# Batch 0 in three product passes, and a deferred "difference" pass for the first three batches

**Profiler page.** How to read it: one execution, slowest core, us unless ns; L and a number is a source line. 1 busy time by engine, 2 the same in 40 slices (tenths; PEclk the granted TensorE clock), 3 DMA queues, 4 the chain that set the end, 5 groups by cost and what they waited for, 6 DMA issues and landing times.

```text
span 265.8 us, 3988 instructions; the slowest of 8 cores (263.9 to 265.8 us)
## 1 busy us (share of the span) xinstructions
PE 218.7 (82%) x1016; PEld 146.1 (55%) x1016; DVE 208.4 (78%) x464; ACT 154.1 (58%) x214; POOL 147.5 (56%) x90
## 2 busy tenths in 40 slices
PE   0007779988898656999779998999999999999994
PEld 0003245545554222356345666888878878888883
DVE  1589899989998888883996698899987286865945
ACT  2018888989998986932045657892266163744400
POOL 4007777767876775998930129000079854565552
PEclk9999999999999999599999999999999999999999
DMA  6999999999999999999700700000012432331412
GB/s 173 308 318 362 334 348 343 287 315 350 335 341 348 327 276 337 325 349 322 240 3 1 239 0 2 0 2 2 0 39 79 160 118 76 122 121 42 149 48 79
DMA packets 17078, 50.65 MB, mean 191 GB/s; under 512 B 1824, under 2 KB 3744, under 8 KB 16928
## 3 DMA queue, kind: packets, MB, share of 16 engines
q1 hardware_dynamic: 17056, 50.40, 57.5%
HBM read 46.20 MB, written 4.19 MB: 190 GB/s over the span
## 4 chain that ended last, share of the span: by engine, by line
PE 33%; DMA 27%; DVE 15%; issue 9%; SPq 5%; POOL 5%; ACT 4%; DVEq 1%; ACTq 0%; POOLq 0%
DMA stream<-x 26%; PE ps L1157 16%; PE ps L1074 5%; PE ps L991 5%; SPq L369 5%; ACT stream L490 3%; DVE w_diff L833 3%; POOL xres L470 2%; DVE h_digits L868 2%; DMA xres<-x 2%; PE ps L1051 1%; DVE masked L811 1%; DVE w_low L827 1%; POOL total L467 1%; PE ps L1104 1%
## 5 line engine op out<-in xcount | busy, mean ns | idle before, releaser
L690 DVE BATCH_NORM_STATS2 stats<-stream 128x6 f32<-128x512 f32 x128 | 84.9, 678 | 17.6 <-DMA stream<-x 17.1
L428 POOL TENSOR_TENSOR node_sums<-node_sums,stream 128x1024 f32<-128x1024 f32 x26 | 61.4, 2362 | 20.2 <-ACT stream L490 19.3
L991 PE MATMUL ps<-stream,ident_r 128*128 128x512 f32 x112 | 56.7, 636 | 15.6 <-ACT stream L490 15.6
L490 ACT ACTIVATE stream<-stream,shift,rstd 128x1024 f32<-128x1024 f32 x54 | 63.9, 1231 | 9.1 <-DVE shift L680 8.0
L991 PEld LDWEIGHTS ps<-stream,ident_r 128*128 128x128 f32 x112 | 20.2, 198 | 46.5 <-issue 46.3
L467 POOL TENSOR_TENSOR total<-total,columns 128x512 f32<-128x512 f32 x13 | 19.0, 1463 | 19.3 <-DVE total L922 19.3
L991 PE MATMUL ps<-own,ident_r 128*128 128x512 f32 x16 | 10.0, 774 | 22.4 <-ACT own L490 22.2
L1157 PE MATMUL ps<-w_high,h_digits 128*128 128x512 f32 x112 | 27.5, 389 | 0.0
L1157 PE MATMUL ps<-w_diff,h_digits 128*128 128x512 f32 x112 | 27.5, 389 | 0.0
L1157 PE MATMUL ps<-w_low,h_digits 128*128 128x512 f32 x104 | 25.7, 391 | 0.3 <-DVE h_digits L868 0.2
L919 DVE TENSOR_TENSOR first<-first,ps 128x512 f32<-128x512 f32 x13 | 8.9, 683 | 19.4 <-POOL xres L470 10.2
(11 more groups left out here) (123 smaller groups left out, 367.3 us busy)
## 6 DMA issues: line engine op xcount, KB each, us to landing
stream<-x SPq DMA_DIRECT2D x64, 512.0 KB, 16.1
xres<-x SPq DMA_DIRECT2D x8, 512.0 KB, 4.3
out<-xres SPq DMA_DIRECT2D x15, 256.0 KB, 2.1
thresholds<-edges SPq DMA_DIRECT2D x2, 896.0 KB, 20.6
thresholds<-edges SPq DMA_DIRECT2D x2, 768.0 KB, 22.0
thresholds<-edges SPq DMA_DIRECT2D x2, 640.0 KB, 19.8
stream<-diagonals SPq DMA_DIRECT2D x1, 1024.0 KB, 17.3
thresholds<-edges SPq DMA_DIRECT2D x2, 512.0 KB, 17.2
```

What stands on the lines that cost most here:

```text
L428: pool.tensor_tensor(hsum[:, :], hsum[:, :], h_of(p, 0), ALU.add).then_inc(s_pool_sum, 1)
L490: act.activation(h_of(p, b), xin[:, p % XPAIRS, b, :], ACT.Relu, bias=shift[:, n:n + 1], scale=rstd[:, n:n + 1]).then_inc(s_h, 1)
L690: return dve.bn_stats(stats[:, t % 2, c // 2, 6 * f:6 * f + 6], xin[:, p % XPAIRS, b, half(f)])
L991: return pe.matmul(ps[:, f, :], ident[:, :], h_of(p, b)[:, half(f)], start=p == 0, stop=True, skip_group_check=True)
```

**Starting point.**

| what | value |
| --- | --- |
| median of 3 runs | 269.45 us (268.47 to 269.74) |
| the profiled execution's own time | 267.34 us |
| its span, slowest core (core 7) | 265.8 us |
| spans of the eight cores | 263.9 to 265.8 us |
| busy in the span: PE, DVE, ACT, POOL | 82%, 78%, 58%, 56% |
| granted TensorE clock, mean by core | 0.987 to 1.000 |
| 168 to 176 us: busy PE, DVE, ACT, POOL | 7.98, 7.48, 7.20, 0.00 us of 8 |
| 176 to 186 us: the same | 10.00, 9.79, 5.26, 0.00 us of 10 |
| 186 to 196 us: the same | 9.89, 9.04, 5.25, 1.84 us of 10 |
| 196 to 204 us: the same | 8.00, 6.70, 4.92, 7.59 us of 8 |
| 204 to 244 us: the same | 39.80, 25.33, 18.44, 24.70 us of 40 |

**Computes.**

```python
h = jnp.maximum(_layernorm(x, axis=-1), 0.0)            # x: 64 x 128 x 1024
adj, struct = ...                                       # 1024 x 1024, from the mean of h and a Gumbel draw
W = adj * struct                                        # struct = common ** 2 / max_common where valid
deg = W.sum(axis=0)
dinv = jnp.where(deg > 0, deg ** (-0.5), 0.0)
Wn = dinv[:, None] * W * dinv[None, :]
xw = jnp.einsum('nbt,to->nbo', xp, weight)
out = jnp.einsum('sd,sbt->dbt', Wn, xw) + bias
x = x + out                                             # back in the order batch, t, n
```

**Patch.** Batch 0 gets the same three passes as the other batches, 48 matmuls where there were 64. TensorE's order for batches 0, 1 and 2 becomes: high(0), the first half of low(0), high(1), the second half of low(0), low(1), high(2), low(2), and then the difference passes diff(0), diff(1), diff(2). Because the banks don't hold nine pairs of sums, ScalarE copies the sums of each high pass to SBUF (`keep_high`), VectorE adds those of the low pass to them (`add_low`), and takes off those of the difference pass (`take_diff`). Batch 1's `scaled_h` is scaled, cut and split in four pieces, between the steps of batch 0. A pass may start when the banks it writes have been read and its digits are there: diff(1) waits for `add_low(1)` and `whole_diff_h(1)`, diff(2) for `take_diff(0)` and `whole_diff_h(2)`. GpSimd's first weighing follows the first `take_diff`.

```diff
...
+        DEFERRED = 3
+        HIGH_BANKS, LOW_BANKS, DIFF_BANKS = ((0, 2), (7, 6), (0, 2)), ((1, 3), (4, 5), (1, 3)), ((7, 6), (4, 5), (7, 6))
+        PASSES = ((0, "high"), (1, "high"), (0, "low"), (1, "low"), (2, "high"), (2, "low"), (0, "diff"), (1, "diff"),
+                  (2, "diff"))
+
+        def pass_count(n, kind, f):
+            return 2 * PASSES.index((n, kind)) + f + 1
+
         def product_count(g, place):
 
-            if g < 4:
-                return g + 1 if g < 2 else 2 + 2 * place + g - 1
-            return 2 + 3 * (g - 2) + place + 1
-
-        def batch_done(n):
-            return s_prod, 2 + 6 * n
+            return 2 * len(PASSES) + 3 * (g - 2 * DEFERRED) + place + 1
+
+        def pass_done(n, kind):
+
+            return s_prod, pass_count(n, kind, 1) if n < DEFERRED else product_count(2 * n + 1, 2)
+
+        def high_count(n):
+            return PIECES * (n + 1) if n < 2 else 2 * PIECES + n - 1
+
+        def low_count(n):
+            return 2 * (n + 1) if n < 2 else n + 3
+
+        def sums_of(n, f):
+
+            return (whole_sums[:, half(f)], total[:, f, :], first[:, f, :])[n]
...
+            def scale_piece(p):
+                scale_h(1, range(PIECE * p, PIECE * (p + 1)))
+
+            def high_piece(p):
+                act.wait_ge(s_cut, PIECES + p + 1)
+                high_h(1, piece(p))
+
+            def whole_high_h(n):
+                act.wait_ge(s_cut, high_count(n))
+                high_h(n)
+
+            def keep_high(n):
+
+                for f in range(2):
+                    act.wait_ge(s_prod, pass_count(n, "high", f))
+                    act.activation(sums_of(n, f), ps[:, HIGH_BANKS[n][f], :], ACT.Copy, scale=(BASE + 1.0) / BASE ** 2
+                                   ).then_inc(s_first, 1)
 
             for p in range(PIECES):
                 act.wait_ge(s_cut, p + 1)
                 high_h(0, piece(p))
                 if p == 1:
                     high_digit(ACT_HIGH[1])
-            scale_h(1)
+            scale_piece(0)
+            scale_piece(1)
+            high_piece(0)
+            scale_piece(2)
+            high_piece(1)
+            scale_piece(3)
+            high_piece(2)
+            high_piece(3)
             for f in range(2):
                 act.wait_ge(s_rep, 2 + f + 1)
                 act.activation(columns[:, half(f)], ps[:, DEGREE_BANK + f, :], ACT.Copy, scale=BASE
                                ).then_inc(s_columns, 1)
+            keep_high(0)
             scale_h(2)
+            keep_high(1)
+            whole_high_h(2)
             add_bias(0)
-            act.wait_ge(s_cut, PIECES + 1)
-            high_h(1)
-            for n in range(OWN):
-                if n:
-                    add_bias(n)
-                for f in range(2):
-                    g = 2 * n + f
-                    if n == 0:
-                        act.wait_ge(s_prod, product_count(g, 0))
-                        act.activation(whole_sums[:, half(g)], ps[:, PRODUCT_BANKS[g][0], :], ACT.Copy, scale=1.0 / BASE
-                                       ).then_inc(s_total, 1)
-                        continue
-                    if g == 2 * OWN - 1:
-                        continue
+            scale_h(3)
+            add_bias(1)
+            keep_high(2)
+            add_bias(2)
+            whole_high_h(3)
+            scale_h(4)
...
+            def low_half(n, f):
+                dve.wait_ge(s_cut, PIECES * n + PIECES // 2 * (f + 1))
+                low_h(n, half(f))
+
+            def cut_second(p):
+                dve.wait_ge(s_scaled_h, p + 1)
+                cut(1, piece(p))
+
+            low_half(0, 0)
+            cut_second(0)
+            low_half(0, 1)
+            cut_second(1)
+            low_digit(VECTOR_LOW[0])
+            cut_second(2)
+            cut_second(3)
+            for i in VECTOR_LOW[1:]:
                 low_digit(i)
+            low_half(1, 0)
+            low_half(1, 1)
 
             def cut_all(n):
...
+            def whole_low_h(n):
+                dve.wait_ge(s_cut, high_count(n))
+                dve.wait_ge(*pass_done(n - 2, "low"))
...
+            def add_low(n):
+
+                for f in range(2):
+                    dve.wait_ge(s_prod, pass_count(n, "low", f))
+                    dve.wait_ge(s_first, 2 * n + f + 1)
+                    dve.scalar_tensor_tensor(out=sums_of(n, f), in0=ps[:, LOW_BANKS[n][f], :], scalar=(BASE + 1.0) / BASE,
+                                             in1=sums_of(n, f), op0=ALU.mult, op1=ALU.add).then_inc(s_summed, 1)
+
+            def take_diff(n, f):
+
+                dve.wait_ge(s_prod, pass_count(n, "diff", f))
+                dve.wait_ge(s_summed, 2 * n + f + 1)
+                if n == 2:
+                    dve.wait_ge(s_y, 2 + f + 1)
+                dve.tensor_tensor(total[:, f, :] if n == 2 else sums_of(n, f), sums_of(n, f), ps[:, DIFF_BANKS[n][f], :],
+                                  ALU.subtract).then_inc(s_total, 1)
+
...
-            cut_all(1)
-            lower_digits(1)
+            whole_diff_h(0)
+            cut_all(2)
+            whole_low_h(2)
+            add_low(0)
             for i in range(C):
                 difference(i)
-            cut_all(2)
-            lower_digits(2)
-            combine(2)
-            combine(3)
-            for n in range(2, OWN):
-                if n == 2:
-                    cut_all(n + 1)
-                    lower_digits(n + 1)
+            whole_diff_h(1)
+            add_low(1)
+            take_diff(0, 0)
+            take_diff(0, 1)
+            add_low(2)
+            cut_all(3)
+            whole_low_h(3)
+            whole_diff_h(2)
+            take_diff(1, 0)
+            take_diff(1, 1)
+            whole_diff_h(3)
+            take_diff(2, 0)
+            take_diff(2, 1)
+            for n in range(DEFERRED, OWN):
                 combine(2 * n)
                 if n + 1 < OWN:
-                    if n > 2:
-                        cut_all(n + 1)
-                        lower_digits(n + 1)
+                    cut_all(n + 1)
+                    whole_low_h(n + 1)
+                    whole_diff_h(n + 1)
                     combine(2 * n + 1)
...
+            def both_halves(n, kind, c):
+
+                which, w_digit, banks = {"high": (0, w_high, HIGH_BANKS), "low": (1, w_low, LOW_BANKS),
+                                         "diff": (2, w_diff, DIFF_BANKS)}[kind]
+                for f in range(2):
+                    last = pe.matmul(ps[:, banks[n][f], :], h_digits[:, n % 2, which, blk(c)], w_digit[:, c, half(f)],
+                                     start=c == 0, stop=c == C - 1)
+                    if c == C - 1:
                         last.then_inc(s_prod, 1)
 
             replicate(DEGREE_BANK, 2, (0, 1))
@@ -1178,25 +1262,47 @@
                 if c % PIECE == 0:
                     pe.wait_ge(s_h_high, c // PIECE + 1)
                 pe.wait_ge(*high_ready(c))
-                whole(0, w_high, c, start=c == 0)
+                both_halves(0, "high", c)
+            for c in range(C // 2):
+                pe.wait_ge(s_h_low, 1)
+                pe.wait_ge(*low_ready(c))
+                both_halves(0, "low", c)
             for c in range(C):
-                if c % (C // 2) == 0:
-                    pe.wait_ge(s_h_low, c // (C // 2) + 1)
-                whole(1, w_high, c)
+                if c % PIECE == 0:
+                    pe.wait_ge(s_h_high, PIECES + c // PIECE + 1)
+                both_halves(1, "high", c)
+            for c in range(C // 2, C):
+                pe.wait_ge(s_h_low, 2)
+                pe.wait_ge(*low_ready(c))
+                both_halves(0, "low", c)
+            pe.wait_ge(s_columns, 2)
             for c in range(C):
-                pe.wait_ge(*low_ready(c))
-                whole(0, w_low, c)
-                whole(1, w_low, c, stop=c == C - 1)
-            for place in range(3):
-                for g in (2, 3):
-                    if place == 1:
-                        pe.wait_ge(s_total, g - 1)
-                    product((g,), place)
-            for g in range(4, 2 * OWN):
-
-                pe.wait_ge(s_total, g - 1)
+                pe.wait_ge(s_h_low, 2 + c // (C // 2) + 1)
+                both_halves(1, "low", c)
+            pe.wait_ge(s_first, 2)
+            pe.wait_ge(s_h_high, high_count(2))
+            for c in range(C):
+                both_halves(2, "high", c)
+            pe.wait_ge(s_summed, 2)
+            pe.wait_ge(s_h_low, low_count(2))
+            for c in range(C):
+                both_halves(2, "low", c)
+            pe.wait_ge(s_first, 4)
+            pe.wait_ge(s_h_diff, 1)
+            for c in range(C):
+                pe.wait_ge(s_diff, c + 1)
+                both_halves(0, "diff", c)
+            pe.wait_ge(s_summed, 4)
+            pe.wait_ge(s_h_diff, 2)
+            for c in range(C):
+                both_halves(1, "diff", c)
+            pe.wait_ge(s_total, 2)
```

(99 more changed lines are left out.)

5 lines of the change are left out of this document (1 added, 4 removed).

**Predicted.** TensorE's pace was taken as the bound from about 170 us; 3.6 us of matmuls saved, against stalls of 1.3 and 4.5 us, put batch 3 1.9 us later, for 271.2 us, range 268.8 to 273.4, chance of slower 0.56.

**Effect.** Slower: a run takes 0.71% more time than it did.

Over 20 runs of each, the kernel before took 269.24 us (median) and the changed kernel 270.9 us. The ratio is 1.0071, with a 95% interval of 1.0049 to 1.0092: the change makes the kernel 0.7% slower, about 1.9 us. The ratio is worked out over fast runs alone (one run of the changed kernel took 289.56 us, with four cores at a lower clock), so it isn't the quotient of the two medians. The changed kernel's profiled run has spans of 266.0 to 270.2 us on its eight cores.

What follows compares the result with a forecast made beforehand.

Steps and rivals of the forecast that it cites:

- TensorE sets the pace, and 16 matmuls less are worth 3.6 us: From about 170 us to the end TensorE sets the pace; batch 0's 48 matmuls for 64 take 3.6 us off.
- VectorE's queue up to diff(0) and diff(1): VectorE's queue from 172.25 us reaches 194.2, in time for diff(0) near 195.5; diff(1) then stalls 1.3 us.
- The stall ahead of diff(2): Batch 2's difference digit, slowed by GpSimd's weighing, comes near 204.9; TensorE could take it at 200.4: 4.5 us stall.
- both kernels run the same queue at TensorE's pace: Claimed for the stretch behind batch 3's start, which was put near 208.6 us, 1.9 us later than before.
- The way to no loss: If GpSimd's weighing leaves VectorE its 1.2 us operations, batch 3 starts at 206.3 us and the time is 269.0.
- The fallen clock adds to the loss: A fall of TensorE's clock in its stalls would add to the loss; no size was given.

**Why the prediction held, and which of its steps did not.**

**The main cause.** The changed kernel is 0.7% slower because GpSimd ends its fifth half 4.8 us later than before, 44.6 instead of 39.8 us after the first product. (A half is a multiplication and an addition on 512 columns of one batch.) GpSimd starts 3.4 us later, at 27.5 instead of 24.1 us. Before, ScalarE had copied batch 0's sums by 15.9 us, and the program held GpSimd back until the difference digit of batch 2 was formed; now batch 0's last pass is a difference pass, and its sums are only whole behind the eight differences of the matrix and three more VectorE operations. GpSimd then takes 17.1 us instead of 15.7 through its fifth half (on a core that kept its clock), since four of its ten operations are slowed by VectorE beside it. `combine(6)`, VectorE's sums for the first half of batch 3, waits for that half; the digits of batch 4 stand behind `combine(6)`, and TensorE can't start batch 4 until 5.8 us after the fifth half: 50.4 us after the first product instead of 48.6. That is the whole loss of 1.9 us.

It is shown by moving GpSimd's line. With GpSimd held back by 5.0 us more the fifth half ended 2.3 us later, batch 4 started 2.2 us later, and the kernel took 274.3 us (1.021 of the kernel before). With two of GpSimd's multiplications left out it ended 1.65 us earlier, batch 4 started 1.76 us earlier, and the ratio fell from 1.0071 to 1.0023, though part of this came from a shorter stall ahead of diff(2). With the difference digit of batch 2 formed first, TensorE reached batch 3 5.3 us earlier and batch 4 still started at 50.5 us; leaving the same two multiplications out of that kernel moved it to 48.7 us. In the changed kernel and in every variant but the one that formed batch 4's digits ahead, a core with a full clock started batch 4 between 5.75 and 5.80 us after the fifth half, however early TensorE was ready.

On six of eight cores there is a second line of the same length. Their clock fell at the stall ahead of diff(2), TensorE by itself reached batch 4 at 50.4 to 50.5 us, on two of them at 51.7, and `combine(6)` waited for TensorE there. So on these cores the loss should go only if both lines get shorter; the line over GpSimd was not removed alone.

**TensorE sets the pace, and 16 matmuls less are worth 3.6 us: half right.** The matmuls are gone and cost 0.227 us each as read. TensorE's holes grew by 5.5 us in exchange (from 1.5 us for the median core before to 7.0 us on a core that kept its clock, up to the last pass), and 5.5 less 3.6 is the 1.9 us. The prediction let batch 3 start 4.0 us earlier where TensorE is never starved, 0.4 more than the matmuls: the gaps other than the stalls did shrink, from 0.6 us before to 0.3 after. The step that a TensorE without holes ahead of diff(2) would bring 3.6 us was wrong for this kernel: with the hole of 3.70 us taken away by forming the difference digit of batch 2 first, the kernel took 1.0064 of the time before, since the time was given back further on.

**VectorE's queue up to diff(0) and diff(1): right.** The prediction expected a stall of 1.3 us ahead of diff(1); it measured 1.37 us, with diff(0) on time.

**The stall ahead of diff(2): right in kind, too long.** Predicted 4.5 us, measured 3.70 us. The low and the difference digit were slow as predicted (2.06 and 2.28 us instead of 1.2), but the cut ahead of them took its short 0.68 us, and `take_diff(0)` and `add_low(2)` took 1.28 us each where the prediction counted 1.4 for such a pair. Holding GpSimd back made both digits 1.2 us and the stall 1.79 us, so GpSimd's work beside VectorE makes up 1.9 us of it. The Trainium skill, page "SBUF — State Buffer", section "Who interferes with whom", states that a VectorE instruction with two inputs in SBUF contends with a GpSimd instruction that reads SBUF, and one with at most one SBUF input, outside VectorE's 2-port modes, doesn't. For two kinds of operation the traces agree: the digit operations with two SBUF inputs went from 1.23 to 2.06 us, and the 0.69 us operations with one input in PSUM stayed at 0.69 us beside a busy GpSimd. The cut, with a single input in SBUF, did slow down in places, from 0.68 to 1.66 us; no run here shows in which mode it ran.

**"Behind it", that is from batch 3 on, "both kernels run the same queue at TensorE's pace": this step failed.** Of the predicted loss of 1.9 us at batch 3, a core with a full clock had 1.2 us, one with the usual fall of the clock 2.8 us. Both then came to nearly the same 50.4 to 50.5 us at batch 4: the first waited there for the line over GpSimd, the second had no wait left but had come later. The kernel before didn't run at TensorE's pace either: it had 0.8 us of hole at batch 4 (median), behind the input that SyncE fetches for batch 3. The prediction looked at GpSimd only as a brake on VectorE, and not at what VectorE waits for from it. That the total came out so near, 270.9 for a predicted 271.2, is partly luck: the stall was taken too long, and the wait at batch 4 was not foreseen.

**The way to no loss: right up to batch 3 only.** The prediction said that if GpSimd leaves VectorE its 1.2 us operations, batch 3 starts 0.4 us earlier than before and the time is 269.0. Held back until the digits were done, GpSimd did leave them and batch 3 started 0.8 us earlier than before, but the kernel took 274.3 us, since batch 4 waited for the later GpSimd. A GpSimd that starts on time and doesn't slow VectorE was not run.

**The fallen clock adds to the loss: hardly.** It fell on six of eight cores and cost 1.6 us at batch 3 on four of them. With the clock held by matmuls of no use in the waits, the kernel still took 1.0062 of the time before, as the line over GpSimd uses up the same time. It did lengthen the stage on the two cores where it lasted longest, by about 1.2 us.

What stays open: with GpSimd's two multiplications left out, the line is no longer set by GpSimd's start but by `take_diff(1)`, VectorE's sums of batch 1, and 0.2% remains, inside its interval. An order of VectorE's queue that starts this line earlier was not tried. That the 3.4 us come from batch 0's difference pass, and not from another part of the change, is read from the queue and the waits; the four-pass form of batch 0 was not put back alone.

**What to carry to other kernels.**

When work is deferred on the engine that sets the pace, follow the results further: the engine that consumes them starts later too, and a buffer that it must release can hold back an engine two steps on. Counting from a fixed event on each core, and comparing when each engine starts its n-th piece of work, showed within one table where the time was lost and where a gain was given back. A large hole on the busiest engine need not be the cause alone: here it could be taken away, or filled, with no clear effect on the time (1.0064 and 1.0062 against 1.0071), because another line ended at the same place. Where two lines end together, removing either one shows little; the one edit that brought the ratio near 1 (1.0023) shortened both.

**What the runs showed of the hardware.**

TensorE's granted clock fell behind waits shorter than the 3.7 us hole, and not on all cores at the same wait. With the difference digit of batch 2 formed first, core 4 had full clock up to a hole of 2.25 us, and then:

```profile
core 4: us, PE busy (x) PEld busy (x) DVE busy (x) ACT busy (x) POOL busy (x), PEclk, DMA share, GB/s
...
206.00:208.00 2.00, 0.47 (x3) 0.04 (x1) 0.29 (x1) 0.00 (x0) 1.79 (x3) 1.00 0.25 93
208.00:210.00 2.00, 1.45 (x6) 1.20 (x7) 0.40 (x1) 0.60 (x1) 1.79 (x2) 0.92 0.39 139
210.00:212.00 2.00, 2.00 (x7) 1.52 (x6) 0.69 (x1) 0.00 (x0) 1.80 (x3) 0.50 0.37 131
```

Here the clock goes to its lower level while TensorE is already busy again. On core 6 of the changed kernel it fell inside the 3.7 us hole, in a stretch without a matmul:

```profile
core 6: us, PE busy (x), PEclk, DMA share, GB/s
...
202.00:205.00 3.00, 0.00 (x0) 0.84 0.23 87
205.00:208.00 3.00, 2.93 (x7) 0.50 0.23 87
```

Back in the kernel with the digit first, the seven other cores passed holes of the same length (2.2 to 2.3 us) at full clock in the same run, and three of them fell behind the next one, of 2.9 us; with batch 4's digits ahead, one core passed the hole of 3.7 us at full clock. What tells them apart stays open.

VectorE's cut of 1024 columns, with one input in SBUF, took 0.68 us alone and 1.66 us beside GpSimd, and GpSimd's multiplication 1.29 us alone and 2.26 us beside VectorE. Once the cut kept its 0.68 us beside GpSimd (at 197.34 on core 2 of the changed kernel), and GpSimd's addition, which ran at the same time, took 1.85 us instead of 1.29.
